# An attention and expert kernel: reciprocals, the split of h, weight waits and the last stores reordered

**Profile.** One profiled execution on the slowest core, in us unless ns is written; L12 is line 12 of the kernel. 1 busy time (PEld: TensorE's weight loads), 2 busy tenths in 40 slices (PEclk: granted clock), 3 DMA queues, 4 the chain that ended last, 5 costly groups with the idle time before them and its releaser, 6 DMA issues.

```text
span 1206.9 us, 20271 instructions
## 1 busy us (share of the span) xinstructions
PE 1032.4 (86%) x4980; PEld 414.7 (34%) x5083; DVE 823.7 (68%) x1107; ACT 426.1 (35%) x751; POOL 649.3 (54%) x596
## 2 busy tenths in 40 slices
PE   2898888888898898842989999999999999999980
PEld 0223333333333333211434444444444444444430
DVE  5877778888888886414773783865959569594355
ACT  7376666666666676741111011101110110111010
POOL 6455667676767772232570660843828257380474
PEclk9999999999999999985999999999999999999995
DMA  6574555555555653013673675655857458583679
GB/s 199 151 238 143 177 161 181 173 180 172 180 176 179 180 153 91 30 54 115 186 180 88 189 180 130 188 138 146 212 156 200 112 161 196 172 201 88 148 174 306
DMA packets 213099, 195.69 MB, mean 162 GB/s; under 512 B 137377, under 2 KB 176289, under 8 KB 207649
## 3 DMA queue, kind: packets, MB, share of 16 engines
q1 hardware_dynamic: 198624, 123.84, 39.9%
q0 software_dynamic: 13856, 70.30, 18.0%
q10 hardware_dynamic: 576, 1.05, 0.2%
HBM read 111.48 MB, written 53.00 MB: 136 GB/s over the span
## 4 chain that ended last, share of the span: by engine, by line
PE 46%; POOL 21%; issue 10%; DVE 9%; DMA 9%; ACT 2%; POOLq 1%; SPq 0%; DVEq 0%
PE rows L1157 23%; PE heads_out L1157 11%; POOL W L444 7%; DVE nm L762 4%; PE heads_out L1072 4%; PE scores L1059 3%; POOL W L443 3%; PE rows L1045 3%; DMA rb<-recips_dram 2%; DMA recips_dram<-rden 2%; POOL us L528 1%; POOL us L531 1%; DMA U<-wpack_dram 1%; POOL U L443 1%; POOL U L444 1%
## 5 line engine op out<-in xcount | busy, mean ns | idle before, releaser
L1157 PE MATMUL rows<-W,U 128*128 (+1 forms) x1739 | 390.0, 381 | 22.8 <-DMA U<-stage 16.8
L762 DVE TENSOR_REDUCE nm<-rows 128x2 f32<-128x1024 f32 x256 | 304.3, 1216 | 59.8 <-PE rows L1045 52.7
L644 ACT ACTIVATE W<-scores 128x512 f32<-128x512 f32 x512 | 284.0, 596 | 154.2 <-PE scores L1059 149.6
L1157 PEld LDWEIGHTS rows<-W,U 128*128 128x128 bf16 x1776 | 174.3, 98 | 233.6 <-issue 28.4
L715 ACT ACTIVATE U<-rows 128x512 f32<-128x512 f32 x78 | 46.4, 597 | 515.4 <-PE rows L1157 505.8
L1157 PE MATMUL heads_out<-W,U 128*128 x868 | 199.9, 383 | 17.2 <-issue 10.1
L1045 PE MATMUL rows<-W,U 96*128 96x512 bf16 x512 | 153.3, 403 | 63.8 <-DVE nm L762 38.8
L444 POOL TENSOR_TENSOR W<-U,W 128x2048 bf16<-128x2048 f32 x42 | 172.7, 4113 | 7.7 <-POOL W L443 7.7
L1059 PE MATMUL scores<-U,W 128*128 128x512 bf16 x467 | 155.7, 387 | 8.6 <-ACT W L644 5.8
L964 DVE TENSOR_TENSOR U<-rows,U 128x512 f32<-128x512 f32 x78 | 53.6, 687 | 155.2 <-ACT U L715 155.0
L971 DVE TENSOR_TENSOR U<-U 128x512 bf16<-128x512 f32 x78 | 144.8, 1856 | 2.7
(11 more groups left out here) (169 smaller groups left out, 737.9 us busy)
## 6 DMA issues: line engine op xcount, KB each, us to landing
U<-wpack_dram POOLq DMA_DIRECT2D x42, 1024.0 KB, 5.8
parts_dram<-U SPq DMA_DIRECT2D x32, 384.0 KB, 4.2
U<-parts_dram SPq DMA_DIRECT2D x32, 384.0 KB, 4.0
W<-parts_dram SPq DMA_DIRECT2D x32, 384.0 KB, 5.2
stage<-slots_dram SPq DMA_DIRECT2D x39, 257.0 KB, 2.9
expert_out_dram<-U SPq DMA_DIRECT2D x39, 256.0 KB
parts_dram<-U SPq DMA_DIRECT2D x32, 256.0 KB, 4.2
stage<-wpack_dram POOLq DMA_DIRECT2D x12, 512.0 KB, 4.9
```

The source lines that it names most:

```text
L644: s.activation(probs[:, w % 2, j, kk, :], sc[u % 2][:, :], ACT.Exp) \
L762: v.tensor_reduce(nm[:, bb.parity, 2 * k:2 * k + 2], p1[k % 2][:, :].rearrange("p (c k) -> p c k", c=2), AX_X, ALU.max, negate=True).then_ ...
L1157: ins = m.matmul(bank, part_of(s_part, k), W[:, bass.ds(at_w, 512)], start=(k == 0 and n == 0), stop=(k == n_chunks - 1 and n == 2))
```

**Old kernel.**

| | us |
|---|---|
| runs | 1200.54, 1203.5, 1214.43 |
| median | 1203.5 |
| the profiled execution, its own time | 1208.66 |
| its span, first to last instruction | 1206.9 |
| TensorE busy | 1032.4 (86%) |
| VectorE, GpSimd, ScalarE busy | 823.7, 649.3, 426.1 |
| mean granted TensorE clock | 0.965 of full |

**Reference program.**

```python
x = x + xcond(layernorm(x), ctx, ctx, lengths)     # 8 heads; the 128 rows of a batch are 8 x 16 channels
x = x + ffn(layernorm(x), gate_w, w1, w3, w2)
# xcond: attn = softmax(SCALE * log(length) * einsum('bhdq,bhdk->bhqk', q, k)); einsum('bhqk,bhdk->bhdq', attn, v)
# ffn, per row t: the two best of 8 experts by softmax(x gate_w); weights scaled to sum 1
#   x1 = silu(x w1[e]); x3 = x w3[e]; out += weight[e] * ((x1 * x3) w2[e])
```

**Modification.**

1. *Reciprocals.* VectorE takes them before the statistics of the new batch; SyncE stores them before it waits for the stored parts and reloads these.
2. *Zero rows.* GpSimd's wait for the first tile's row to be loaded; ScalarE's stores go behind its first copy of x.
3. *h.* The bfloat16 product is written straight from PSUM and silu; the float32 product goes back into its PSUM bank; the rest is taken from there. `hbuf` goes. TensorE's up-products wait for the rest (`h_lo`), not for the product.
4. *Weights.* A new semaphore `w_up_ready` after four chunks, which up-products wait for; down-products read the tile's expert again and wait for `w_ready`. The conversion of an expert starts after the last up-products of expert e-2 (`etab` gets a row for it), its last two chunks wait for that expert's down-products; the first two loads are issued ahead of the wait.
5. *Passed tiles.* TensorE no longer waits for turned h of a tile that isn't needed.
6. *Last stores.* GpSimd stores batches 0 to 5 in its own queue, between the gathers; SyncE stores the other ten.

```diff
@@ SyncE, slot
+                if behind:
+                    sp.wait_ge(S["rec_ready"], b.n)
+                    sp.dma_start(recips_dram[...], rden[:, :]).then_inc(S["rec_out"], 16)
+                if ahead2:
                     sp.wait_ge(S["keys_out"], b.n * 48 + 144)
...
                     reload(pbt, 0)
-                if behind:
-                    sp.wait_ge(S["rec_ready"], b.n)
-                    sp.dma_start(recips_dram[...], rden[:, :]).then_inc(S["rec_out"], 16)
@@ GpSimd
+            def expert(e, e_par, w2_free=None):
                 for ch in range(NCH2):
+                    if ch == NCH_UP and w2_free is not None:
+                        hold(S["tiles_done"], w2_free)
...
+                    if ch == NCH_UP - 1:
+                        g.nop().then_inc(S["w_up_ready"], 1)
                 g.nop().then_inc(S["w_ready"], 1)
             hold(S["cv_zero"], 1)
             hold(S["zero_ready"], 1)
+            hold(xrow_in[0], 16)
...
+                    for ch in range(2):
+                        load(e, ch)
+                    up_last = pool.value_load(etab[0:1, 2, bass.ds(e - 2, 1)], min_val=2, max_val=2 * T)
                     last = pool.value_load(etab[0:1, 1, bass.ds(e - 2, 1)], min_val=1, max_val=T + 1)
-                    hold(S["tiles_done"], last)
-                    expert(e, par)
+                    hold(S["up_ready"], up_last)
+                    expert(e, par, last)
...
+            def put_out(b):
+                hold(S["own_done"], b + 1)
+                pool.dma_start(out[b:b + 1].rearrange("o p d -> p o d"), xres[:, b:b + 1, :]) \
+                    .then_inc(S["own_out"], 16)
             for b in range(B):
                 gather(b)
                 if 2 <= b < OWN + 2:
                     combine(b - 2)
+                if 3 <= b < OWN + 3:
+                    put_out(b - 3)
@@ ScalarE: the four zero stores (line 702) move from before x_high(0, 0) to behind it
@@ VectorE, slot: the reciprocals (lines 804 to 807) move from behind maximum 6 to before line 790
@@ VectorE, tile
-                    half_h = hbuf[:, n * 512:(n + 1) * 512]
+                    gated, silu = up[n][1], act_g[:, n * 512:(n + 1) * 512]
                     dve.wait_ge(S["silu_done"], t * 2 + n + 1)
                     if not first:
-                        dve.wait_ge(S["h_lo"], t * 2 + n - 1)
-                    v.tensor_tensor(half_h, up[n][1], act_g[...], ALU.mult).then_inc(S["h_ready"], 1)
+                        dve.wait_ge(ht_in[n], t * 16)
+                    v.tensor_tensor(hb[:, n, 0, :], gated, silu, ALU.mult).then_inc(S["h_hi"], 1)
+                    dve.wait_ge(S["h_hi"], t * 2 + n + 1)
+                    v.tensor_tensor(gated, gated, silu, ALU.mult).then_inc(S["h_ready"], 1)
                     dve.wait_ge(S["h_ready"], t * 2 + n + 1)
-                    if not first:
-                        dve.wait_ge(ht_in[n], t * 16)
-                    v.tensor_copy(hb[:, n, 0, :], half_h).then_inc(S["h_hi"], 1)
-                    dve.wait_ge(S["h_hi"], t * 2 + n + 1)
-                    v.tensor_tensor(hb[:, n, 1, :], half_h, hb[:, n, 0, :], ALU.subtract).then_inc(S["h_lo"], 1)
+                    v.tensor_tensor(hb[:, n, 1, :], gated, hb[:, n, 0, :], ALU.subtract).then_inc(S["h_lo"], 1)
@@ TensorE
-                    pe.wait_ge(S["w_ready"], ready)
+                    pe.wait_ge(S["w_up_ready"], ready)
...
-                        pe.wait_ge(S["h_ready"], t * 2 - 1 + n)
+                        pe.wait_ge(S["h_lo"], t * 2 - 1 + n)
             def down_tile(t, par, first=False):
+                ready = pe.value_load(tab[0:1, 2, bass.ds(t, 1)], min_val=1, max_val=E)
                 off = half_of(t)
+                pe.wait_ge(S["w_ready"], ready)
@@ TensorE, a tile that isn't needed (and the same after the loop)
-                        for n in range(2):
-                            pe.wait_ge(ht_in[n], t * 16)
                         pe.wait_ge(S["yb_ready"], t - 1)
                         m.nop().then_inc(S["tiles_done"], 1)
```

More of the change, by code:

```diff
@@ L390, in _ @@
             store_tile(T - 1, 0)
[L393 to L397, removed]
+            for b in range(OWN, B):
+                sp.wait_ge(S["comb_done"], b - OWN + 1)
                 sp.dma_start(out[b:b + 1].rearrange("o p d -> p o d"), xres[:, b:b + 1, :]) \
                     .then_inc(S["out_done"], 16)
-            sp.wait_ge(S["out_done"], 16 * B)
+            sp.wait_ge(S["out_done"], 16 * (B - OWN))
+            sp.wait_ge(S["own_out"], 16 * OWN)
         @block.gpsimd
@@ L547, in _, with load @@
             slots(pool, slot)
[L550 to L557, removed]
+            def load(e, ch):
+                pool.dma_start(stage2[:, ch % 2, :], wpack[bass.ds(e, 1), :, ch * CH2:(ch + 1) * CH2].rearrange(
+                    "o p c -> p (o c)")).then_inc(w2_in[ch % 2], 16)
+            def expert(e, e_par, w2_free=None):
                 for ch in range(NCH2):
+                    if ch == NCH_UP and w2_free is not None:
+                        hold(S["tiles_done"], w2_free)
                     steps = Steps(hold, S["chunk2_steps"], (e - 1) * NCH2 + ch, 2)
@@ L564, in expert @@
                     if ch + 2 < NCH2:
-                        load(ch + 2)
+                        load(e, ch + 2)
+                    if ch == NCH_UP - 1:
+                        g.nop().then_inc(S["w_up_ready"], 1)
                 g.nop().then_inc(S["w_ready"], 1)
@@ L576, in _ @@
                 hold(xt_in[par], 16)
+            for ch in range(2):
+                load(1, ch)
             expert(1, 1)
@@ L697, in _ @@
             s.activation(len_f[:, 0:1], zero[:, :], ACT.Silu).then_inc(S["table_prep"], 1)
[L698 to L702, removed]
             def x_high(t, par, first=False):
@@ L719, in _ @@
             x_high(0, 0, first=True)
+            act.wait_ge(S["cv_zero"], 1)
+            act.wait_ge(S["zero_ready"], 1)
+            for e in range(1, E, 2):
+                r = act.value_load(etab[0:1, 0, e:e + 1], min_val=0, max_val=E * REG - P)
+                act.dma_start(zs[bass.ds(r, P), :], cv[:, :]).then_inc(S["zero_act"], 16)
             x_high(1, 1)
@@ L789, in slot @@
                 maxima(range(3, 6))
+                if pv.within(0, B - 1):
+                    dve.wait_ge(S["den_in"], b.n * 16)
+                    if pv.within(1, B - 1):
+                        dve.wait_ge(S["rec_out"], b.n * 16 - 16)
+                    v.reciprocal(rden[:, :], den[:, :]).then_inc(S["rec_ready"], 1)
                 lb = b.plus(3)
@@ L801, in slot @@
                     v.bn_aggr(mv1[:, lb.parity, :], st1[:, :]).then_inc(S["st1_ready"], 1)
-                maxima(range(6, 7))
-                if pv.within(0, B - 1):
-                    dve.wait_ge(S["den_in"], b.n * 16)
-                    if pv.within(1, B - 1):
-                        dve.wait_ge(S["rec_out"], b.n * 16 - 16)
-                    v.reciprocal(rden[:, :], den[:, :]).then_inc(S["rec_ready"], 1)
-                maxima(range(7, 8))
+                maxima(range(6, 8))
                 if routes:
@@ L1233, in _ @@
             with pe.Else():
-                for n in range(2):
-                    pe.wait_ge(ht_in[n], T * 16)
                 pe.wait_ge(S["yb_ready"], T - 1)
```

23 lines of the change are left out of this document (13 added, 10 removed).

**Effect.** Change in run time: -2.1%.

| | us |
|---|---|
| kernel before, ten runs | median 1207.26 (1200.54 to 1224.78) |
| kernel after, ten runs beside them | median 1182.08 (1178.70 to 1183.00) |
| ratio after to before | 0.9791, 95% interval 0.9761 to 0.9821 |
| forecast | 1174.5, range 1160 to 1192 |
| profiled execution of after | 1191.04, span 1189.2 |

The change gains 25.2 us by the medians; the forecast's sum was 30.2. The runs of before also lie 24 us apart, those of after 4. Without the two longest of before (1222.07 and 1224.78, over 1.5% above the shortest, which counts as the slow state) the medians differ by 22.5 and the means by 25.2.

What follows compares the result with a forecast made beforehand. TensorE's own pace bounds the expert half, GpSimd most attention slots. Terms 6.8 + 1.0 + 17.6 + 3.1 + 0 + 1.7 = 30.2 us take the profiled 1208.66 to 1178.5; adjusted to the median, 1174.5, range 1160 to 1192.

Steps and rivals of the forecast that it cites:

- Reciprocals earlier: Attention half: earlier reciprocals and store shorten GpSimd's broadcast waits in slots 1, 2, 3, 13; 6.8 us, -5 to 15.
- rival (a): Attention slots 1 to 3 and 13: broadcast hidden anyway, TensorE's chain with the exponentials takes over; 1181.3 us, chance 0.12.
- Zero rows: Start of the expert half: first tile's row loads without eight stores beside it; +1.0 us, -3 to 4.3.
- h from PSUM: Expert loop: three PSUM-reading operations ready h sooner, all seven waits ahead of down-products and slow passes go; 17.6 us.
- weights sooner: Expert loop: conversions start earlier, up-products wait for four chunks of six, three waits for weights go; 3.1 us.
- One more register load: TensorE ahead of each down-product: the added register load and wait are hidden; 0 us.
- Rival (c): TensorE's sequencer becomes the bound at the register load ahead of 37 down-products; 1217 us, chance 0.05.
- Tail: End: VectorE starts its ten batches sooner, but gathers are late next, delayed by GpSimd's six stores; +1.7 us.
- Rival (d): Tail: gathers aren't late, GpSimd's stores fall into its waits; 8 to 10 us more gain, 1166, chance 0.03.
- its signs: Profile signs: TensorE's stage near 580 us, no later down-product idle over 1 us, last gather 2 to 4 us later.
- Rival (b): Expert loop: VectorE stays held by GpSimd, so the 17.6 us stays lost; 1192.1 us, chance 0.11.
- Rival (e): Expert loop: TensorE pays for VectorE's longer quiet chain, 19.2 us come off; 1193.7 us, chance 0.02.

Runs made afterwards that it cites:

- the nine kernels above: Profiled kernels with GpSimd's six stores and whole gathers, three_more_loads (three extra register loads per down-product) left out; span ends 33.6 us after TensorE's last product in the mean.
- the three batches: Follow-up timings of edits to the kernel after, each batch on another chip beside the kernel before; medians of the edited kernels 1177.35 to 1200.04 us.
- weights_as_before: Kernel after with conversions again starting after the expert before last's last down-product and up-products waiting for all six chunks: 1200.04 us, ratio 0.9907.

**Why the prediction was right or wrong.**

The time came within the range, 7.6 us above the forecast; faster was right. By its own steps:

- *Reciprocals earlier, 6.8.* Right in the mechanism, and rival (a) fell with it. That the profile shows 6.4 is in part luck, for it is spread otherwise: slot 1 kept 9.98 of its wait, slots 1 to 3 gained 3.1 where 4.95 was expected, and slots 11 to 14 gained 4.0 where 1.82 was. From slot 2 on the edit is worth 5.3 to 5.9; by the medians it is worth more, 13.4 to 14.7. VectorE's cover for the sums held in all slots but the last two, where it stood 9.3 us, as before (9.2).
- *Zero rows, +1.0.* Missed in sign: undone, it gained 2.2 to 3.4. The step that failed is the account of the loss: the range's lower end, -3, had the size, but "may lose as much" counted only traffic beside the row, and left out SyncE's wait for the zero rows ahead of row 1.
- *h from PSUM, 17.6, and weights sooner, 3.1.* All seven waits for h and all three for weights went, with 0.69 to 0.70 for each operation, and the stage gained 22.4 for 20.7. But the prices of the two are wrong taken singly: by the medians h alone gains 0 and weights alone 6.4, by the stage 6.1 and 7.0. The forecast took both from one trace as if each wait would just vanish; it did not ask what is late next after h, which was the conversion, 48.0 us against TensorE's 46.6.
- *One more register load, 0.* Right where tiles always run: three more show little there, and the one shows no idle from 600.69 to 1108. Rival (c) fell.
- *Tail, +1.7.* "What is late next is the gathers" was right, the size was not: it is -3.3 in the profile, -1.3 by the mean of the nine kernels above, and nothing in the medians. Rival (d) fell. The six stores were counted at 3.2 and delay the gathers by 2.8; the missing step, as the rows above read, is that the gathers are paced by GpSimd, 1.25 us each, so that a TensorE that ends sooner leaves them further behind. VectorE's earlier start then buys nothing.
- Of its signs three missed: TensorE's stage took 591.5, not near 580; a wait of 2.49 stood ahead of the last down-product; the last gather came 7.9 later against TensorE's end, not 2 to 4.
- Rival (b) fell by the 0.69 to 0.70 of lines 977 to 985. Rival (e) fell too: from 600.69 on a tile takes 15.54 us with the longer chain, as before. Its rule ("VectorE: DVE Perf Modes", section "Rules for kernel authors", of the Trainium skill) leaves a choice for results of TensorE; with GpSimd at work beside, reading PSUM three times was the better branch, 1182.1 against 1192.6.

Sum: 30.2, less 3.2 to 4.4 for the zero rows and 1.7 to 5 for the tail, is 21 to 25; the stage of the two h and weight edits gives 1.7 back. Measured are 22.5 to 25.2 in the first result. The medians' own parts (13.4 to 14.7, + 16.9 - 3.4) make 26.9 to 28.2; the kernel before had medians of 1207.3 to 1212.9 in the first result and the three batches, so a difference of some 3 between such sums isn't explained by these runs, and stays open.

**What to carry to other kernels.**

Where two waits lie on the same side of a loop of releases, add up both sides before pricing either: an edit of one alone can gain little or nothing, and the pair more than the sum of both. A wait that orders a queue behind a moved group of transfers moves with it, so follow the group's last transfer to everything that waits for it. An engine that ends sooner gains only as much as the queue behind it can follow: look at its pace for each instruction, not only at its last one.

**What the hardware showed unexpectedly.**

An indirect gather of 128 rows holds GpSimd about 0.95 us whether a row has 1 KB or 2 KB. VectorE writes 128x512 float32 into PSUM in 0.70 us, as fast as it writes SBUF. In weights_as_before, after a wait of 3.25 us, a pass of up-products took 12.22 us with a granted clock of 0.68 in its first 5.3 us, 3 us of them at 0.50, the lower of its two levels (1.2 GHz); after waits of 3.27 and 3.38 in the same execution it took 10.53, with a granted clock of 1.00 (2.4 GHz) in the first 5.3 us of each.
